# Second cross attention of a Perceiver kernel: order of its score matmuls, of its transposition queue and of its last weight loads

## The chip, the core and the metric

The program runs on one core of one Trainium2 chip. A core has five engines that run side by side and wait for each other through semaphores: TensorE (matmuls, with its weight loads), VectorE, ScalarE, GpSimd and SyncE (SP), which here does nothing but issue DMAs. The metric is the device time of one execution in microseconds (us). The median of three runs is 1493.2 us, between 1490.7 and 1496.46.

## What is computed

The kernel is two layers of a Perceiver: in each, 64 latents per batch entry (8 entries, 256 wide) attend to a context of 1601 rows of 192, then to themselves, and then pass a mixture of experts. The change lies in the cross attention of the second layer:

```python
xn = layer_norm(x, g_x, b_x)                  # 8 x 64 x 256
cn = layer_norm(context, g_c, b_c)            # 8 x 1601 x 192
q = (xn @ Wq).reshape(B, N, H, DH).transpose(0, 2, 1, 3)     # 16 heads of 64
k = (cn @ Wk).reshape(B, M, H, DH).transpose(0, 2, 1, 3)
v = (cn @ Wv).reshape(B, M, H, DH).transpose(0, 2, 1, 3)
attn = softmax(einsum('bhid,bhjd->bhij', q, k) * DH ** -0.5, axis=-1)
out = einsum('bhij,bhjd->bhid', attn, v)
return out.transpose(0, 2, 1, 3).reshape(B, N, INNER) @ Wo
```

## The kernel before

`stage_l1_cross` has three blocks. The first makes the queries and folds the key weights into them, so that scores are taken straight against the normalised context, and readies the context of batch entry 0. The second is the loop, and most of the stage: `STEPS` = 64 steps, 8 for each of the 8 batch entries (below: batches), each step for 128 of a batch's 1024 query rows. The third turns the results, multiplies by the value weights `wvA` and `wvB`, and by `wo`.

The loop, step t:

- TensorE takes the scores of t in two halves of the keys, 1024 and 577 (`score`, L2826 to L2841). The keys lie in 13 tiles of 128, the last of which has 65. Each half is five passes with parts of the query (`qAh` twice, `qAl` and `qSB` with 128 rows, `q5` with 64), each pass two matmuls: 512 and 512 columns in the first half, 512 and 65 in the second. Then it weighs the context with the exponentials of step t-2 (`weigh`, 39 matmuls of some 193 columns, L2852 to L2855). Scores of t, then weighing of t-2: that is its program order.
- VectorE takes the maximum of each half (L2907), makes the shift from both (L2911), and splits the 32-bit exponentials into a high and a low half of 16 bits (`lo_half`, L2916).
- ScalarE makes the exponentials twice, in 32 and in 16 bits (L2892, L2893).
- SP transposes the exponentials through DMA (`turn_exps`, L2803): 16 blocks of 128x128 for the first half of the keys, 10 for the second, into `eT`, of which there are two. Where TensorE weighs, it waits for them.

Beside this the context of the next batch is made ready, tile by tile: moments on VectorE (`stage0`), the root on GpSimd, the norm on ScalarE two steps later (`norm`), the split on VectorE (`stage2`), and the transposition of the tile by SP (`turn_tile`, L2680, three blocks of 128x128). `coming_tiles(t, later)` says which of the 13 tiles have their turn in step t; in the kernel before these are 3, 3, 2, 3 and 2 tiles in five steps, and for SP these are steps 2 to 6 of a batch (counted from 0). After tile 6 and after tile 12 SP loads a part of the context of the batch after next (`load_context`, L275, 672 and 576 KB). At the first step of a batch TensorE waits, ahead of each half of the scores, for the last two tiles of that half: 6 and 7, and 11 and 12.

All DMAs of the stage are issued by SP, in its program order; a wait of SP holds back all that stands behind it. In the loop, SP issues in each step the second exponentials of t-1, then the tiles with a load behind tile 6 and tile 12, then the first exponentials of t.

The value weights and `wo` are loaded at the beginning of the third block, and behind them the weights of the next stage (`coming.load`).

Of the kernel before, what the change touches and what calls it, by code (L numbers as in the profile page):

```python
# [10 lines left out]
F32 = mybir.dt.float32  # L11
F16 = mybir.dt.float16
# [5 lines left out]
P = 128  # L18
B, N, D = 8, 64, 256
# [3 lines left out]
M, CD = 1601, 192  # L23
KT = -(-M // P)
MP = KT * P
TAIL = M - (KT - 1) * P
CB = CD - P
# [45 lines left out]
class Core:  # L73
# [23 lines left out]
    def sem(self, name):  # L97
        self.sems.append(self.nc.alloc_semaphore(name=name))
        return self.sems[-1]
# [154 lines left out]
class L1CrossWeights:  # L254
# [18 lines left out]
    def load_context(self, sp, j, part):  # L273
        tiles = slice(0, self.SPLIT) if part == 0 else slice(self.SPLIT, KT)
        sp.dma_start(self.raw[:, tiles, :], self.core.dram["c_ctx"][j, :, :].rearrange("(n p) k -> p n k", p=P)[:, tiles, :])\  # L275
            .then_inc(self.raw_loaded[part], 16)
# [2279 lines left out]
def stage_l1_cross(core, ready, coming, after):  # L2556
# [10 lines left out]
    nc, d = core.nc, core.dram  # L2567
    DH = 64
    W = H * DH
    PR = H // 2  # L2570
    HN = H * N
    G = HN // P
    VW = CD + 1
    SCALE = float(DH) ** -0.5
    halves = [slice(0, N), slice(N, P)]
# [7 lines left out]
    STEPS = B * G  # L2583
# [7 lines left out]
    LO = ONE + VW  # L2591

    with ExitStack() as ctx:
        sb = lambda name, shape, dt=F32, to=ctx: to.enter_context(nc.sbuf_tensor(f"l1x_{name}", shape, dt))
        sem = lambda name: core.sem(f"l1x_{name}")

        aA, aB = sb("aA", [P, B, G, P]), sb("aB", [P, B, G, CB])
        gcol, bcol, gscale = sb("gcol", [P, 2]), sb("bcol", [P, 2]), sb("gscale", [P, 2])
        lctx = ctx.enter_context(ExitStack())
        lsb = lambda name, shape, dt=F32: sb(name, shape, dt, lctx)  # L2600
        qAh, qAl = lsb("qAh", [P, B, HN], F16), lsb("qAl", [P, B, HN], F16)
        qSB = lsb("qSB", [P, B, HN], F16)
        q5 = lsb("q5", [DH, B, HN], F16)
        w_loaded = sem("w_loaded")
# [35 lines left out]
        gscaled = sem("gscaled")  # L2640


        c16 = lsb("c16", [P, 2, KT, LO + CB + CD], F16)
        ch, cl = c16[:, :, :, 0:LO + CB], c16[:, :, :, LO + CB:LO + CB + CD]
        ct = ready.ct

# [17 lines left out]
        shifted, weighed, rdenned, out_taken = sem("shifted"), sem("weighed"), sem("rdenned"), sem("out_taken")  # L2664
# [7 lines left out]
        def turned_tile(eng, n):  # L2672
            if n >= 0:
                eng.wait_ge(turned[n % 2], 16 * (n // 2 + 1))

        def turn_tile(sp, j, m):
            nth = j * KT + m
            turned_tile(sp, nth - 2)
            sp.wait_ge(c_lo.sem, c_lo.at(j, m))
            sp.dma_start(ct[:, j % 2, m, :].rearrange("p (c k) -> p c k", k=P), c16[:, j % 2, m, HI:HI + 3 * P],  # L2680
                         transpose=True).then_inc(turned[nth % 2], 16)
# [5 lines left out]
        with ExitStack() as pctx, nc.Block() as block:  # L2687
# [6 lines left out]
            @block.sync  # L2694
            def _(sp):
                for columns, name in ((gcol, "L1_xattn_g_c"), (bcol, "L1_xattn_b_c")):
                    values = d[name].rearrange("(k o) -> k o", o=1)
                    sp.dma_start(columns[:, 0:1], values[0:P, :]).then_inc(w_loaded, 16)
                    for half in halves:
                        sp.dma_start(columns[half, 1:2], values[P:CD, :]).then_inc(w_loaded, 16)  # L2700

                sp.wait_ge(q_done, PR)
                for m in range(KT):
                    turn_tile(sp, 0, m)
                    if m in (SPLIT - 1, KT - 1):
                        load_context(sp, 1, 0 if m < KT - 1 else 1)
# [81 lines left out]
        with ExitStack() as pctx, nc.Block() as block:  # L2788
            bank = lambda what, n: pctx.enter_context(nc.psum_tensor(f"l1x_{what}_loop", [P, n, 512], F32))
            psS, psO = bank("psS", 6), bank("psO", 2)  # L2790

            coming_tiles = lambda t, later: [m for m in range(KT) if m * 5 // KT == t % G - later] if t < STEPS - G else []
            block_of = lambda m, lo: m + 8 * lo if m < 8 else 16 + m - 8 + (KT - 8) * lo
            scores_of = lambda u: psS[:, u % 3 * 2:u % 3 * 2 + 2, :].rearrange("p c n -> p (c n)")[:, 0:KEYS[u % 2]]

            @block.sync
            def _(sp):
                def turn_exps(t, h):
                    first, blocks = 16 * h, ROOM[h] // P * 2
                    sp.wait_ge(e_split, 2 * t + h + 1)  # L2800
                    if t >= 2:
                        sp.wait_ge(weighed, t - 1)
                    sp.dma_start(eT[t % 2][:, first:first + blocks, :],  # L2803
                                 e16[h][t % 2][:, :, :].rearrange("p a n -> p (a n)"),
                                 transpose=True).then_inc(e_turned[h][t % 2], 16)

                for t in range(STEPS):
                    j = t // G + 1
                    if t:
                        turn_exps(t - 1, 1)  # L2810
                    for m in coming_tiles(t, 2):
                        turn_tile(sp, j, m)
                        if j + 1 < B and m in (SPLIT - 1, KT - 1):
                            load_context(sp, j + 1, 0 if m < KT - 1 else 1)
                    turn_exps(t, 0)
                turn_exps(STEPS - 1, 1)

            @block.gpsimd
# [5 lines left out]
            @block.tensor  # L2824
            def _(pe):
                def score(t, h):  # L2826
                    u, b, cols = 2 * t + h, t // G, slice(t % G * P, (t % G + 1) * P)
                    if t % G == 0:
                        for m in (HALF[h][-2], HALF[h][-1]):
                            turned_tile(pe, b * KT + m)  # L2830
                    if u >= 3:
                        pe.wait_ge(exped, u - 2)
                    passes = ((qAh, 0, P), (qAh, 2 * P, P), (qAl, 0, P), (qSB, P, P), (q5, P, DH))
                    for i, (q, x, rows) in enumerate(passes):
                        for c in range(2):
                            ms = HALF[h][4 * c:4 * c + 4]
                            keys = P if ms[-1] < KT - 1 else TAIL
                            ins = pe.matmul(psS[:, u % 3 * 2 + c, 0:len(ms) * keys].rearrange("p (n k) -> p n k", k=keys),  # L2838
                                            q[0:rows, b, cols], ct[0:rows, b % 2, ms[0]:ms[-1] + 1, x:x + keys],
                                            start=(i == 0), stop=(i == len(passes) - 1))  # L2840
                    ins.then_inc(scored, 1)  # L2841

                def weigh(t):
                    s, ps = t // G % 2, psO[:, t % 2, :]
                    if t >= 2:
                        pe.wait_ge(out_taken, t - 1)
                    for h in range(2):
                        pe.wait_ge(e_turned[h][t % 2], 16 * (t // 2 + 1))
                        for m in HALF[h]:
                            keys = P if m < KT - 1 else TAIL  # L2850
                            hi, lo = [eT[t % 2][0:keys, block_of(m, k), :] for k in range(2)]
                            pe.matmul(ps[:, 0:VW], hi, ch[0:keys, s, m, ONE:LO], start=(m == 0), stop=False,  # L2852
                                      skip_group_check=True)
                            pe.matmul(ps[:, 1:VW], hi, cl[0:keys, s, m, :], start=False, stop=False, skip_group_check=True)  # L2854
                            ins = pe.matmul(ps[:, 0:VW], lo, ch[0:keys, s, m, ONE:LO], start=False, stop=(m == KT - 1),  # L2855
                                            skip_group_check=True)
                    ins.then_inc(weighed, 1)

                for t in range(STEPS + 2):
                    if t < STEPS:  # L2860
                        score(t, 0)
                        score(t, 1)
                    if t >= 2:
                        weigh(t - 2)
# [84 lines left out]
                        lo_half(t, 0)  # L2949

        lctx.close()
        wo, wvA, wvB = sb("wo", [P, PR, D]), sb("wvA", [P, W]), sb("wvB", [P, W])
        aTA, aTB = sb("aTA", [P, 2, 2, B, N]), sb("aTB", [P, 2, 2, B, N])
        outT = sb("outT", [P, PR, TOK])
        wv_loaded, wo_loaded = sem("wv_loaded"), sem("wo_loaded")


        JOBS = [(kind, g) for p in range(G // 2) for kind, g in (("A", 2 * p), ("B", 2 * p), ("A", 2 * p + 1))]
# [4 lines left out]
        with ExitStack() as pctx, nc.Block() as block:  # L2963
# [3 lines left out]

            @block.sync
            def _(sp):
                sp.dma_start(wvA[:, :], d["L1_xattn_Wv"][0:P, :]).then_inc(wv_loaded, 16)  # L2970
                for half in halves:
                    sp.dma_start(wvB[half, :], d["L1_xattn_Wv"][P:CD, :]).then_inc(wv_loaded, 16)
                sp.dma_start(wo[:, :, :], d["L1_xattn_Wo"].rearrange("(c p) n -> p c n", p=P)).then_inc(wo_loaded, 16)
                coming.load(sp)

            @block.gpsimd
# [255 lines left out]
```

## Time and profile before

| | |
|---|---|
| median of three runs | 1493.2 us |
| the profiled execution | 1495.99 us, its span 1494.1 us |
| mean granted TensorE clock | 0.949 |
| TensorE matmuls busy | 1309.9 us (88% of the span) |
| VectorE, ScalarE, GpSimd busy | 955.5, 810.1, 324.3 us |
| the loop of the second cross attention | about 621 to 1119 us of the span |

Times of rows are microseconds from the start of the span. The engines are PE (TensorE matmuls), PEld (its weight loads), DVE (VectorE), ACT (ScalarE), POOL (GpSimd) and SPq (the DMA issues of SyncE). The chain of work that ended last is spread thinly over the whole program, so the loop is read from its waits and its timeline. The granted clock of TensorE has two levels here, 1.00 (2.4 GHz) and 0.50 (1.2 GHz); a figure between is a mean over a stretch.

### The profile page before, as it was taken

The numbers are of one execution on the slowest core, as the hardware profiler recorded it, in microseconds if no ns is written. First come the engines' busy times: TensorE is split into PE (matmuls) and PEld (weight loads), VectorE is DVE, ScalarE is ACT, GpSimd is POOL, SyncE is SP. The second block draws the span as 40 slices with busy tenths as digits, with TensorE's granted clock in tenths as the row PEclk, the third lists the DMA queues.
The fourth block names the chain that finished last, engine by engine and source line by source line (L and its number), as shares of the span: only waits on it lengthen the run. The fifth ranks groups of instructions, "written<-read, shape, count | busy, mean of one in ns | idle before, by whom it ended". The sixth has DMA issues, their size and how long they took to land. (4 is left out here: it accounts for less than half of the span.)

```text
span 1494.1 us, 37281 instructions
## 1 busy us (share of the span) xinstructions
PE 1309.9 (88%) x14952; PEld 951.5 (64%) x14952; DVE 955.5 (64%) x2183; ACT 810.1 (54%) x1343; POOL 324.3 (22%) x566
## 2 busy tenths in 40 slices
PE   6999999978877887899998988989988889956798
PEld 4787878854654774365666665656664447746697
DVE  6566766644667755876776767757542256668864
ACT  5776666734336523685775856758542144434422
POOL 3223232212321001143251432514000131110000
PEclk9999999998998999999999999999998899988999
DMA  5112412001125420377879777886865110305300
GB/s 142 54 54 62 155 45 57 7 4 34 29 100 164 140 92 6 80 146 145 164 137 175 140 144 164 138 164 130 143 115 169 42 29 15 114 29 201 125 2 16
DMA packets 316038, 144.68 MB, mean 97 GB/s; under 512 B 269544, under 2 KB 297516, under 8 KB 315868
## 3 DMA queue, kind: packets, MB, share of 16 engines
q1 hardware_dynamic: 315868, 142.30, 41.2%
q8 instruction: 121, 1.98, 0.6%
q14 instruction: 49, 0.40, 0.1%
HBM read 71.86 MB, written 0.52 MB: 48 GB/s over the span
## 5 line engine op out<-in xcount | busy, mean ns | idle before, releaser
L2907 DVE TENSOR_REDUCE l1x_tops<-l1x_psS_loop 128x1 f32<-128x1024 f32 (+1 forms) x128 | 126.4, 987 | 67.0 <-PE l1x_psS_loop L2838 66.1
L2892 ACT ACTIVATE y<-l1x_psS_loop,l1x_minus_top 128x1024 f32<-128x1024 f32 x64 | 71.3, 1114 | 136.9 <-DVE l1x_minus_top L2911 103.2
L2852 PE MATMUL l1x_psO_loop<-l1x_c,region 128*128 128x193 f16 (+1 forms) x416 | 107.6, 259 | 19.5 <-DMA region<-l1x_e 19.5
L2916 DVE TENSOR_TENSOR l1x_e<-y,l1x_e 128x1024 f16<-128x1024 f32 x64 | 78.3, 1223 | 62.7 <-ACT l1x_e L2893 62.7
L716 ACT ACTIVATE l0x_e<-l0x_psS,l0x_rn 128x1024 f32<-128x1024 f32 x104 | 110.7, 1111 | 11.8 <-PE l0x_psS L579 9.5
L2838 PE MATMUL l1x_psS_loop<-region,l1x_qAh 128*128 128x512 f16 (+1 forms) x512 | 109.5, 336 | 5.2 <-ACT l1x_e L2893 3.2
L2852 PE MATMUL l1x_psO_loop<-l1x_c,l1x_eT 128*128 128x193 f16 (+1 forms) x416 | 103.4, 249 | 9.6 <-DMA l1x_eT<-l1x_e 9.6
L2855 PE MATMUL l1x_psO_loop<-l1x_c,region 128*128 128x193 f16 (+1 forms) x416 | 107.3, 258 | 0.0
L2854 PE MATMUL l1x_psO_loop<-l1x_c,region 128*128 128x192 f16 (+1 forms) x416 | 107.3, 258 | 0.0
L2855 PE MATMUL l1x_psO_loop<-l1x_c,l1x_eT 128*128 128x193 f16 (+1 forms) x416 | 103.2, 248 | 0.0
L2854 PE MATMUL l1x_psO_loop<-l1x_c,l1x_eT 128*128 128x192 f16 (+1 forms) x416 | 102.9, 247 | 0.0
L2628 POOL TENSOR_SCALAR l1x_minus_mean<-l1x_aggr 128x1 f32<-128x1 f32 x91 | 41.2, 453 | 268.8 <-DVE l1x_aggr L2618 263.8
L491 POOL TENSOR_TENSOR l0x_rn<-l0x_kss,minus_half 128x2 f32<-128x2 f32 x52 | 45.8, 881 | 212.2 <-DVE l0x_kss L773 212.2
L704 ACT ACTIVATE l0x_ksq<-l0x_psP 128x256 f32<-128x256 f32 x104 | 39.9, 383 | 83.7 <-PE l0x_psP L552 82.8
L579 PE MATMUL l0x_psS<-l0x_qb,l0x_kh 64*128 64x256 f16 x832 | 77.1, 270 | 0.0
L2838 PEld LDWEIGHTS l1x_psS_loop<-region,l1x_qAh 128*128 128x128 f16 x512 | 39.5, 98 | 57.4 <-issue 30.3
L2893 ACT ACTIVATE l1x_e<-l1x_psS_loop,l1x_minus_top 128x1024 f16<-128x1024 f32 x64 | 70.8, 1107 | 0.0
L2631 POOL TENSOR_TENSOR l1x_rstd<-l1x_rstd,minus_half 128x1 f32<-128x1 f32 x91 | 64.8, 712 | 7.6
L2838 PE MATMUL l1x_psS_loop<-region,l1x_q 64*128 64x512 f16 (+1 forms) x256 | 65.9, 338 | 0.0
L2838 PE MATMUL l1x_psS_loop<-region,l1x_qSB 128*128 128x512 f16 (+1 forms) x256 | 65.0, 336 | 0.0
L2838 PE MATMUL l1x_psS_loop<-region,l1x_qAl 128*128 128x512 f16 (+1 forms) x256 | 64.7, 335 | 0.0
L2852 PEld LDWEIGHTS l1x_psO_loop<-l1x_c,region 128*128 128x128 f16 (+1 forms) x416 | 42.9, 103 | 28.0 <-issue 27.6
(492 smaller groups left out, 4035.5 us busy)
## 6 DMA issues: line engine op xcount, KB each, us to landing
region<-in_c_l_experts SPq DMA_DIRECT2D x32, 512.0 KB, 4.6
region<-in_c_l_experts SPq DMA_DIRECT2D x36, 384.0 KB, 4.6
region<-in_c_ctx SPq DMA_DIRECT2D x8, 672.0 KB, 4.9
l0x_cA<-in_c_ctxT SPq DMA_DIRECT2D x24, 192.0 KB, 2.5
l0x_cB<-in_c_ctxT SPq DMA_DIRECT2D x48, 96.0 KB, 2.5
region<-in_c_ctx SPq DMA_DIRECT2D x8, 576.0 KB, 4.7
l0x_cA<-in_c_ctxT SPq DMA_DIRECT2D x8, 256.0 KB, 3.0
l0x_cB<-in_c_ctxT SPq DMA_DIRECT2D x16, 128.0 KB, 3.4
```

Of the source, the lines that this page charges most:

```text
L491: pool.tensor_tensor(rn[:, at], kss[:, at], core.minus_half[:, 0:2], ALU.pow).then_inc(rnorms, 1)
L579: ins = pe.matmul(psS[:, g % 2, a, c * HQ * N:(c + 1) * HQ * N], k[part, g % 4, cols], qb[part, g // KT, q, c, :, :].rearrange("p h q -> p ...
L716: act.activation(e32[:, g % 4, :], psS[:, g % 2, :, :].rearrange("p a n -> p (a n)"), ACT.Exp, scale=rn[:, g % 4:g % 4 + 1]).then_inc(expe ...
L2631: pool.tensor_tensor(rstd[:, m:m + 1], rstd[:, m:m + 1], core.minus_half[:, 0:1], ALU.pow)\
L2838: ins = pe.matmul(psS[:, u % 3 * 2 + c, 0:len(ms) * keys].rearrange("p (n k) -> p n k", k=keys), q[0:rows, b, cols], ct[0:rows, b % 2, ms[ ...
L2852: pe.matmul(ps[:, 0:VW], hi, ch[0:keys, s, m, ONE:LO], start=(m == 0), stop=False, skip_group_check=True)
L2854: pe.matmul(ps[:, 1:VW], hi, cl[0:keys, s, m, :], start=False, stop=False, skip_group_check=True)
L2855: ins = pe.matmul(ps[:, 0:VW], lo, ch[0:keys, s, m, ONE:LO], start=False, stop=(m == KT - 1), skip_group_check=True)
L2892: act.activation(e32[h][:, 0:KEYS[h]], ps, ACT.Exp, bias=bias)
L2893: act.activation(e16[h][t % 2][:, 0, 0:KEYS[h]], ps, ACT.Exp, bias=bias).then_inc(exped, 1)
L2907: dve.tensor_reduce(tops[:, t % 2, h:h + 1], scores_of(2 * t + h), AX.X, ALU.max).then_inc(topped, 1)
L2916: dve.tensor_tensor(e16[h][t % 2][:, 1, 0:KEYS[h]], e32[h][:, 0:KEYS[h]], e16[h][t % 2][:, 0, 0:KEYS[h]], ALU.subtract).then_inc(e_split, 1)
```

## The change

Four things are changed in `stage_l1_cross`:

- In the second half of the scores (h = 1) each pass issues the matmul of 65 columns ahead of that of 512.
- `coming_tiles` spreads the 13 tiles over six steps: 3, 2, 2, 2, 2 and 2, for SP steps 2 to 7 of a batch.
- SP issues the first exponentials of t ahead of the tiles and loads of that step, no longer behind them.
- The value weights and `wo` are loaded by SP in step `STEPS - G + 2` = 58, the third step of the last batch, once the batch before is weighed. They go into memory that is free by then: the slot of `c16` of the even batches, and the part of `qAh` of batches 0 to 3; these two are kept open to the end of the stage for it.

```diff
+        qAh, c16 = sb("qAh", [P, B, HN], F16), sb("c16", [P, 2, KT, 2 * CD + CB + 16], F16)
+        free = c16[:, B % 2, :, :].rearrange("p n k -> p (n k)").bitcast(F32)
+        wvA, wvB = free[:, 0:W], free[:, W:2 * W]
+        wo = qAh[:, 0:4, :].rearrange("p b n -> p (b n)").bitcast(F32).rearrange("p (c n) -> p c n", n=D)
+        wv_loaded, wo_loaded = sem("wv_loaded"), sem("wo_loaded")
...
-            coming_tiles = lambda t, later: [m for m in range(KT) if m * 5 // KT == t % G - later] if t < STEPS - G else []
+            coming_tiles = lambda t, later: [m for m in range(KT) if m * 6 // KT == t % G - later] if t < STEPS - G else []
...
                     if t:
                         turn_exps(t - 1, 1)
+                    turn_exps(t, 0)
                     for m in coming_tiles(t, 2):
                         turn_tile(sp, j, m)
                         if j + 1 < B and m in (SPLIT - 1, KT - 1):
                             load_context(sp, j + 1, 0 if m < KT - 1 else 1)
-                    turn_exps(t, 0)
+                    if t == STEPS - G + 2:
+
+                        sp.wait_ge(weighed, STEPS - G)
+                        sp.dma_start(wvA, d["L1_xattn_Wv"][0:P, :]).then_inc(wv_loaded, 16)
+                        for half in halves:
+                            sp.dma_start(wvB[half, :], d["L1_xattn_Wv"][P:CD, :]).then_inc(wv_loaded, 16)
+                        sp.dma_start(wo, d["L1_xattn_Wo"].rearrange("(c p) n -> p c n", p=P)).then_inc(wo_loaded, 16)
...
-                        for c in range(2):
+
+                        for c in (0, 1) if h == 0 else (1, 0):
...
             def _(sp):
-                sp.dma_start(wvA[:, :], d["L1_xattn_Wv"][0:P, :]).then_inc(wv_loaded, 16)
-                for half in halves:
-                    sp.dma_start(wvB[half, :], d["L1_xattn_Wv"][P:CD, :]).then_inc(wv_loaded, 16)
-                sp.dma_start(wo[:, :, :], d["L1_xattn_Wo"].rearrange("(c p) n -> p c n", p=P)).then_inc(wo_loaded, 16)
                 coming.load(sp)
```

## Rows read from the trace of the kernel before

**Rows 1.** The waits of TensorE, 650 to 1050: waiter, releaser, us, times, longest

```profile
PE l1x_psO_loop L2852 <- DMA region<-l1x_e: 19.5, 11, 2.9
PE l1x_psO_loop L2852 <- DMA l1x_eT<-l1x_e: 7.0, 8, 2.2
```

**Rows 2.** The timeline of a step without waits: start, us, instruction

```profile
1099.12 0.26 PE L2852 MATMUL l1x_psO_loop<-l1x_c,region 128*128 128x193 f16 x1
...
1102.40 1.03 PE L2838 MATMUL l1x_psS_loop<-region,l1x_qAh 128*128 128x512 f16 x4
...
1103.70 0.59 PE L2838 MATMUL l1x_psS_loop<-region,l1x_qSB 128*128 128x512 f16 x2
...
1104.04 2.49 SPq L2803 DMA_TRANSPOSE region<-l1x_e  x1
...
1104.23 0.60 PE L2838 MATMUL l1x_psS_loop<-region,l1x_q 64*128 64x512 f16 x2
...
1104.76 0.67 PE L2838 MATMUL l1x_psS_loop<-region,l1x_qAh 128*128 128x512 f16 x4
...
1105.51 0.41 PE L2838 MATMUL l1x_psS_loop<-region,l1x_qSB 128*128 128x512 f16 x2
...
1105.85 0.42 PE L2838 MATMUL l1x_psS_loop<-region,l1x_q 64*128 64x512 f16 x2
...
1106.20 0.26 PE L2852 MATMUL l1x_psO_loop<-l1x_c,l1x_eT 128*128 128x193 f16 x1
```

**Rows 3.** The timeline of SP, steps 11 to 14: start, us of issue

```profile
717.30 1.88 SPq L2803 DMA_TRANSPOSE l1x_eT<-l1x_e  x1
719.28 1.87 SPq L2803 DMA_TRANSPOSE l1x_eT<-yT  x1
...
738.60 2.63 SPq L2680 DMA_TRANSPOSE region<-l1x_c  x2
741.28 0.57 SPq L275 DMA_DIRECT2D region<-in_c_ctx  x1
741.95 4.02 SPq L2803 DMA_TRANSPOSE region<-l1x_e  x1
```

**Rows 4.** DMA issues (last column: us to landing); whole program, then 735 to 752

```profile
region<-l1x_c SPq DMA_TRANSPOSE x104, 2.4
...
l1x_wo<-in_L_xattn_Wo SPq DMA_DIRECT2D x1, 1024.0 KB, 8.2
...
region<-l1x_e SPq DMA_TRANSPOSE x32, 4.5
...
region<-l1x_e SPq DMA_TRANSPOSE x1, 6.2
```

**Rows 5.** The timeline of TensorE at a batch's border; in brackets its wait

```profile
748.24 0.24 PE L2852 MATMUL l1x_psO_loop<-l1x_c,region 128*128 128x193 f16 x1 [1.96 <-DMA region<-l1x_e]
```

**Rows 6.** Stretches of the loop: length, busy us by engine, granted clock, DMA

```profile
681.00:742.00 61.00, 56.95 (x464) 38.03 (x462) 42.13 (x98) 41.63 (x73) 20.85 (x52) 0.97 0.83 154
...
748.60:752.00 3.40, 3.40 (x24) 3.17 (x22) 1.83 (x4) 3.28 (x4) 2.84 (x7) 0.50 1.22 127
```

**Rows 7.** The end of the stage: timeline, and a stretch with its granted clock

```profile
1120.11 0.35 SPq L2970 DMA_DIRECT2D l1x_wvA<-in_L_xattn_Wv  x1
...
1123.33 0.59 SPq L2973 DMA_DIRECT2D l1x_wo<-in_L_xattn_Wo  x1
...
1128.77 1.97 PE L3008 MATMUL l1x_psV_end<-l1x_aTA,l1x_wvA 128*64 128x512 f32 x4 [4.92 <-DMA l1x_wvB<-in_L_xattn_Wv]
...
1137.91 1.08 PE L3012 MATMUL l1x_psV_end<-l1x_aTB,l1x_wvB 64*64 64x512 f32 x4
...
1128.80:1137.60 8.80, 8.80 (x28) 4.12 (x28) 1.53 (x2) 1.92 (x3) 0.00 (x0) 0.50 1.04 406
```

**Rows 8.** A long wait of TensorE in another stage, and the clock behind it

```profile
436.91 1.49 PE L1120 MATMUL l0a_psS<-ident,l0a_e 128*66 128x128 f32 x6 [5.87 <-DVE l0a_e L1316]
...
434.60:441.20 6.60, 4.29 (x19) 3.56 (x20) 5.03 (x9) 1.83 (x3) 0.00 (x0) 0.50 0.00 0
```

## What the change would do, forecast from these rows

> **What bounds the kernel now.** I read the change first and looked only at the stretch that it touches. In the 400 us from 650 to 1050, the middle of the loop of the second cross attention, TensorE waits for one thing alone: a transposed block of exponentials that has not landed, 19.5 us in 11 waits for one buffer and 7.0 us in 8 for the other, 26.5 us together [rows 1]. Otherwise matmuls follow each other without a pause. So the loop is bound by TensorE, and by the queue of SP where TensorE waits.
>
> A step without waits lasts 1106.20 - 1099.12 = 7.08 us, from the first weighing matmul of one step to that of the next [rows 2]. I call T(t) the moment at which SP issues the first exponential transposition of step t; where SP is idle this is when VectorE has finished the low half. In [rows 2] T(62) = 1104.04, while the scores of step 63 begin at 1102.40 for the first half of the keys and at 1104.76 for the second. So **the second half of the scores of step t+1 starts at T(t) + 0.7**. The transposition lands 4.5 us after its issue [rows 4]; the weighing that reads it starts two steps on, which is T + 9.3 (1102.40 + 3.80 + 7.08 = 1113.28, with 3.80 the length of the scores, 1106.20 - 1102.40): 4.8 us of slack.
>
> The waits come from SP's time. Back to back, the two transpositions of a step cost about 1.9 us each, since the issue at 717.30 is followed at 719.28 and that one is over at 721.15; a context tile costs 2.63 / 2 = 1.3 us; a context load costs 0.6 us and makes the transposition behind it take 4.02 instead of 1.9 [rows 3] and land 6.2 us after its issue instead of 4.5 [rows 4]. Thirteen tiles and two loads are 16.9 + 5.4 = 22.3 us; in five steps SP also issues 5 x 3.8 = 19 us of exponentials: 41.3 us of work in 5 x 7.08 = 35.4 us. The debt of 6 us exceeds the slack of 4.8, and the last two or three steps of a batch wait; the last of these waits is 1.96 us in the batch shown [rows 5].
>
> Such a wait also costs clock. At 748.6 to 752.0, right behind the 1.96 us, the granted clock is 0.50, that is 1.2 GHz instead of 2.4, and TensorE, busy all the while, does half the work: 3.4 x 0.5 = 1.7 us lost. The stretch 681 to 742 has 0.97, which is (1 - 0.97) x 61 = 1.8 us, one such drop; of the eight stretches of 61 us from 620 on, five are like it [rows 6]. Five drops are 8.5 us. **The loop loses 26.5 + 8.5 = 35.0 us**, the most that a better order on SP could win.
>
> At the end of the stage TensorE waits 4.92 us for the value weights, whose issue begins only at 1120.11, and then runs at 0.50 from 1128.8 to 1137.6 [rows 7].
>
> **The change part by part.** (1) *Six steps, with the tiles behind the exponentials.* The steps with tiles now have 3, 2, 2, 2, 2, 2 tiles, and in each SP issues the second exponentials of t-1, the first of t, the tiles, and then a load if there is one. A step with two tiles costs SP 1.9 + 2.6 + 1.9 = 6.4 us, under 7.08, so no debt grows but for the three-tile step (0.6 us, made good in the next) and the two steps with a load, 6.4 + 0.6 + 2.1 = 9.1 us each, 2.0 of debt that shrinks by 0.7 a step. That is inside the 4.8 us of slack: the 35.0 us of waits and clock inside the batches go. What is late next in the loading step is the second block of exponentials, now behind the load: issued at T + 5.0, landing at T + 11.2 to 11.5, wanted at T + 11.3, when the first 24 weighing matmuls are done. I take 0.3 us in six batches, 1.8 us.
>
> But the last two tiles, 11 and 12, now go out in the last step of a batch, and behind the transposition of that step, which waits for VectorE's split. TensorE wants them for the second half of the very first scores of the next batch, at T(7) + 0.7. SP needs 1.9 us for the exponentials and 1.3 for tile 11, and tile 12 lands 2.4 us after its issue [rows 4]: T(7) + 5.6 without debt. Debt left from the load three steps earlier is 2.0 - 2 x 0.7 = 0.6. So TensorE stands **4.9 us without debt, 5.5 us with it**, with the weighing of step 6 queued behind the wait on its engine, and VectorE's maxima and ScalarE's exponentials waiting for TensorE. Before, tile 12 went out a step earlier. There are seven batch borders; the last has no load ahead of it: 6 x 5.5 + 4.9 = 37.9 us. No other work on TensorE can cover this, as the engine works in program order.
>
> For the clock after such a wait the nearest row is another stage's: a wait of 5.87 us until 436.91, with 0.50 granted to 441.2 [rows 8], so 4.3 us at half speed, 2.1 us lost. Ends: 1.7 us (3.4 us at half speed, [rows 6]) and 4.4 us (8.8 us, [rows 7]). I take 2.1, as its wait is the most alike: 7 x 2.1 = 14.7. The loop now loses 37.9 + 14.7 + 1.8 = 54.4 us instead of 35.0: **+19.4 us**.
>
> (2) *The short score matmul first.* In the second half of the keys each pass has 512 columns and 65. In [rows 2] three such pairs take 1105.51 - 1104.76 = 0.75, 0.25 a pair, which is the columns alone, so a weight load is hidden even by the short one. Only the change between passes of 128 rows and of 64 rows costs something, and it costs the same behind a long matmul (1104.23 - 1103.70 = 0.53 for two, against 6 in 1.30, 0.43 for two: 0.10) as behind a short one (1105.85 - 1105.51 = 0.34 against 0.25: 0.09). The order then changes nothing: 0. No row shows the new order, so the bounds are the two such changes beside this half won or lost in each of 64 steps, 2 x 0.095 x 64: -12 and +12 us.
>
> (3) *The end's weights in the last batch.* The wait of 4.92 us goes. Then 8.8 us at half speed would have been 4.4 us at full: a group of four value matmuls took 1.97 us there and 1.08 right after [rows 7]. TensorE is busy through it, and what feeds it, the first three copies out of PSUM, is done by then: I take 4.1 us, ends 0 (if the clock falls all the same) and 4.4. Sum: -9.0 us.
>
> Four loads, 2 MB, now stand in SP's queue in the third step of the last batch, right behind the first exponentials of that step. Their wait for the weighing of batch 6 costs nothing, since that weighing is ahead of this step's scores on TensorE. Queued behind them is the second block of exponentials of the step. Before, the loads took from 1120.11 until the last landed at 1123.33 + 8.2 = 1131.5 [rows 4, 7], 11.4 us. From T + 1.9 this is T + 13.3, and a transposition behind a load lands some 2 us after it (6.2 - 4.5 = 1.7): T + 15.3, where T + 11.3 was wanted. One wait of 4.0 us, with 1.7 of clock: +5.7. Ends: 0, if the transposition is not held, and 8.4 (6 + 2.4). I take 5.7, because a load of 576 KB does hold the one behind it. The Trainium skill (DMA: Bandwidth & Descriptors, section on the anatomy of one DMA) puts a transfer at about 2 us and its bytes at 436 GB/s; by that 2 MB would be through in 6.8 us, the exponentials would arrive in time, and the sum would be 5.7 us lower. The trace's 11.4 us for the same loads speaks against it.
>
> **Sum.** 19.4 + 0 - 9.0 + 5.7 = +16.1 us. The profiled execution took 1495.99 (span 1494.1 and 1.9 around it), which gives 1512.1. It stands 2.8 us over the median of 1493.2; on the median's scale the forecast is **1509**.
>
> **The rivals.** *A, not slower: the border costs little.* The whole change turns on the price of a border. If it is 6.3 us or less, seven of them (44.0) are paid by the 35.0 and the 9.0, and the change is not slower. With no debt and 3.4 us of half clock a border is 4.9 + 1.7 = 6.6: 46.2 - 35.0 - 9.0 = +2.2, with the weights holding nothing up: 1495. For: the six steps have little debt. Against: every wait over 4 us that I read has more than 3.4 us of low clock behind it [rows 7, 8].
> *B, the clock stays low longer*, 8.8 us as at 1128.8 [rows 7]: 7 x 2.3 = 16 us more, 1525. Against: behind that wait TensorE had stood or paused several times before.
> *C, the weights are hidden:* the second exponentials pass or land in time, 5.7 us less: 1504. By the skill's figure above this is what should happen; the 11.4 us of the trace make it the less likely.
> *D, faster:* the short matmul first takes away both row changes of its half (-12) and A holds besides: 1483. Against: the change costs the same behind either length [rows 2].
> That tile 12 is not late at all would need SP to issue it ahead of the split, which the program's order excludes.
>
> **How the numbers follow.** Chances: forecast 0.45, C 0.18, B 0.14, A 0.15, D 0.08. A measurement tells about 0.5% from no change, 7.5 us: slower than 1500.7 are the forecast, B and C, 0.77; A is the same, 0.15; D is faster, 0.08. The range reaches from A, with half of what the reorder could win (1490), to B (1526), and so takes in the bounds of the weights; D and the worse half of B are left out. The forecast's own range is 1502 to 1517.
>
> **What would show it.** In the profile of after: seven waits of TensorE on the second half of the scores, each for a context tile's transposition, 5 to 5.5 us; a granted clock of 0.50 right behind each; no wait of 1 us or more for exponentials inside batches 1 to 6; one of about 4 us in the last batch, behind the weights; the end's value matmuls right behind the transposes, without a wait. The forecast is wrong if these borders show under 4 us, if waits for exponentials stay, or if a score pass of the second half lasts other than 1.44 us.

## The result and the profile after

The changed kernel takes 1539.59 us (median of 4 runs, 1535.45 to 1541.27) against 1494.53 of the kernel before beside it: a ratio of 1.030, 95% interval 1.027 to 1.033. It is slower, as forecast, but by 45 us where 16 were forecast, and outside the range of 1490 to 1526.

The page of the kernel after, its span and TensorE's row:

```profile
span 1537.5 us, 37281 instructions
## 1 busy us (share of the span) xinstructions
PE 1323.5 (86%) x14952; PEld 955.0 (62%) x14952; DVE 956.4 (62%) x2183; ACT 811.2 (53%) x1343; POOL 325.1 (21%) x566
```

The waits of TensorE in the kernel after, 650 to 1110 (waiter, releaser, us, times, longest):

```profile
PE l1x_psS_loop L2852 <- issue: 44.5, 7, 7.2
PE l1x_psO_loop L2866 <- DMA region<-region: 12.6, 7, 2.9
PE l1x_psO_loop L2866 <- DMA l1x_eT<-yT: 1.4, 3, 0.7
```

Before there were two groups of waits, for first exponentials, 26.5 us [rows 1]. These are gone. In their place stand seven waits of the scores, one at each batch border (the profile names no releaser, "issue"; in all seven the trace has tile 12's transposition landing 0.1 us before the wait ends), and ten for second exponentials (`region<-region`, `l1x_eT<-yT`). How they come about is read from SP, steps 10 to 15, in the second batch, and step 58, where the weights are loaded:

```profile
713.05 1.86 SPq L2809 DMA_TRANSPOSE region<-l1x_e  x1
715.01 5.50 SPq L2686 DMA_TRANSPOSE region<-l1x_c  x3
720.60 1.36 SPq L2809 DMA_TRANSPOSE region<-region  x1
722.06 2.16 SPq L2809 DMA_TRANSPOSE l1x_eT<-l1x_e  x1
724.31 2.92 SPq L2686 DMA_TRANSPOSE region<-l1x_c  x2
...
728.78 2.07 SPq L2809 DMA_TRANSPOSE region<-l1x_e  x1
730.94 3.45 SPq L2686 DMA_TRANSPOSE region<-l1x_c  x2
734.44 0.57 SPq L275 DMA_DIRECT2D region<-in_c_ctx  x1
735.11 2.53 SPq L2809 DMA_TRANSPOSE region<-region  x1
737.73 3.04 SPq L2809 DMA_TRANSPOSE l1x_eT<-l1x_e  x1
...
744.91 1.92 SPq L2809 DMA_TRANSPOSE region<-l1x_e  x1
...
752.22 2.55 SPq L2809 DMA_TRANSPOSE l1x_eT<-l1x_e  x1
754.86 2.52 SPq L2686 DMA_TRANSPOSE region<-l1x_c  x2
...
1119.61 1.93 SPq L2809 DMA_TRANSPOSE region<-l1x_e  x1
1121.59 0.99 SPq L2825 DMA_DIRECT2D l1x_c<-in_L_xattn_Wv  x1
1122.64 1.14 SPq L2827 DMA_DIRECT2D l1x_c<-in_L_xattn_Wv  x2
1123.82 0.59 SPq L2828 DMA_DIRECT2D l1x_qAh<-in_L_xattn_Wo  x1
1124.51 6.05 SPq L2809 DMA_TRANSPOSE region<-region  x1
```

The step with three tiles runs from 713.05 to 722.06, 9.0 us of SP where a step without waits lasts 7.08; it is the longest of seven such steps, and the others take 7.6 to 8.9. The two-tile step behind it takes 6.7, the step with the first load 737.73 - 728.78 = 8.95, the next two 7.2 and 7.3. VectorE's split of the last step, in its timeline:

```profile
749.35 1.23 DVE L2930 TENSOR_TENSOR l1x_e<-y,l1x_e 128x1024 f16<-128x1024 f32 x1 [1.38 <-ACT l1x_e L2907]
```

It ends at 750.58. SP issues the transposition 1.6 us later (752.22), and the two tiles from 754.86 on. This lateness of SP behind the split is its debt. TensorE's timeline: the second half of an ordinary score, a wait inside the batch, the border, the wait in the last batch, and the stage's end:

```profile
713.69 0.67 PE L2852 MATMUL l1x_psS_loop<-region,l1x_qAh 128*128 128x65 f16 x4
...
714.44 0.41 PE L2852 MATMUL l1x_psS_loop<-region,l1x_qSB 128*128 128x65 f16 x2
714.78 0.42 PE L2852 MATMUL l1x_psS_loop<-region,l1x_q 64*128 64x65 f16 x2
715.13 0.26 PE L2866 MATMUL l1x_psO_loop<-l1x_c,l1x_eT 128*128 128x193 f16 x1
...
740.62 0.26 PE L2866 MATMUL l1x_psO_loop<-l1x_c,region 128*128 128x193 f16 x1 [1.98 <-DMA region<-region]
...
758.60 0.64 PE L2852 MATMUL l1x_psS_loop<-region,l1x_qAh 128*128 128x65 f16 x2 [7.20 <-issue]
...
1134.19 0.26 PE L2866 MATMUL l1x_psO_loop<-l1x_c,region 128*128 128x193 f16 x1 [3.14 <-DMA region<-region]
...
1171.73 1.09 PE L3002 MATMUL l1x_psR_end<-ident,l1x_aA 128*128 128x128 f32 x8 [0.67 <-ACT l1x_aTA L3060]
1172.78 1.08 PE L3016 MATMUL l1x_psV_end<-l1x_aTA,l1x_c 128*64 128x512 f32 x4
1173.79 1.08 PE L3020 MATMUL l1x_psV_end<-l1x_aTB,l1x_c 64*64 64x512 f32 x4
```

At the border TensorE stands for 7.20 us where it waited 1.96 before [rows 5]. At the end the value matmuls follow the transposes without a wait, at 1.08 us a group; before, they waited 4.92 and took 1.97 [rows 7]. Two stretches of the loop (length, busy us by engine, granted clock, DMA) show the clock behind a border's wait and behind a wait inside a batch:

```profile
758.60:763.10 4.50, 4.50 (x22) 2.62 (x23) 1.60 (x5) 0.74 (x1) 0.00 (x0) 0.50 0.89 204
...
811.00:814.30 3.30, 3.30 (x10) 0.96 (x7) 0.17 (x1) 2.42 (x7) 0.00 (x0) 0.50 0.56 111
```

Where the time went, in both traces: the loop, from its first matmul to its last, grew from 498.0 to 546.1 us (+48.0), the end of the stage, from there to the next stage's first matmul, shrank from 60.4 to 50.9 (-9.5), and the stages around it, whose instructions are the same, differ by +4.9.

### The profile page after: what moved, and what is told of

Its sections match the earlier page's. It is cut to its first block and busy times, and to the rows that moved or that the text cites. A ratio compares the mean times of both kernels' runs of the same rounds, so it can differ in the third digit from the quotient of the medians.

```text
span 1537.5 us, 37281 instructions
## 1 busy us (share of the span) xinstructions
PE 1323.5 (86%) x14952; PEld 955.0 (62%) x14952; DVE 956.4 (62%) x2183; ACT 811.2 (53%) x1343; POOL 325.1 (21%) x566
## 5 line engine op out<-in xcount | busy, mean ns | idle before, releaser
L2852 PE MATMUL l1x_psS_loop<-region,l1x_qAh 128*128 128x512 f16 (+1 forms) x512 | 115.2, 349 | 49.7 <-issue 44.5
L2635 POOL TENSOR_SCALAR l1x_minus_mean<-l1x_aggr 128x1 f32<-128x1 f32 x91 | 54.7, 601 | 311.2 <-DVE l1x_aggr L2625 307.0
L716 ACT ACTIVATE l0x_e<-l0x_psS,l0x_rn 128x1024 f32<-128x1024 f32 x104 | 110.7, 1111 | 11.8 <-PE l0x_psS L579 9.5
L2852 PE MATMUL l1x_psS_loop<-region,l1x_qAl 128*128 128x512 f16 (+1 forms) x256 | 68.3, 350 | 0.0
L2852 PE MATMUL l1x_psS_loop<-region,l1x_qSB 128*128 128x512 f16 (+1 forms) x256 | 68.1, 349 | 0.0
L1638 PE MATMUL l1f_psH<-l1f_gh,l1f_wh 128*128 128x128 f16 x240 | 48.7, 237 | 12.4 <-DVE l1f_gl L1819 12.4
```

Of the source, the lines that this page charges most:

```text
L716: act.activation(e32[:, g % 4, :], psS[:, g % 2, :, :].rearrange("p a n -> p (a n)"), ACT.Exp, scale=rn[:, g % 4:g % 4 + 1]).then_inc(expe ...
L1638: ins = pe.matmul(psH[:, s, i, kk * P:(kk + 1) * P], part(w, j, k, slice(col, col + P)), x[:, j % 2, c, :], start=(c == 0 and a == 0), sto ...
L2635: pool.tensor_scalar(minus_mean[:, m:m + 1], aggr[:, m, 0:1], -1.0, None, ALU.mult).then_inc(meaned.sem, 1)
```

## The experiments

Each ratio stands against the kernel before, run on the same chip. The quoted text of each run is what was expected of it before it ran.

**Long matmul in front again.**

```diff
-                        for c in (0, 1) if h == 0 else (1, 0):
+                        for c in range(2):
```

> The changed kernel with the long score matmul in front again, all else as changed. Theory (the border of a batch is what costs): no difference, since a second-half score pass lasts 1.445 us after the change and 1.440 before it; 64 x 0.005 = 0.3 us, so 1539 against 1539.6. Rival (the order of the two matmuls costs): the change between 64-row and 128-row passes would show the difference, up to 12 us less, 1528.

1536.14 us, ratio 1.027 (1.025 to 1.030), which overlaps the changed kernel's. The borders wait 43.9 us instead of 44.5. The order of the two matmuls does not make the loss.

**Tiles first in every step.**

```diff
                     if t:
                         turn_exps(t - 1, 1)
-                    turn_exps(t, 0)
                     for m in coming_tiles(t, 2):
...
+                    turn_exps(t, 0)
```

> The changed kernel with SP's order of before: in each step the tiles and loads ahead of the first exponentials, still over six steps. Theory (tiles 11 and 12 are late because they stand behind the transposition of the last step, which waits for the split): the seven border waits, 44.5 us, fall to under 1 us each, and the clock that falls behind them, 15 us, is not lost; the waits inside batches, 13.7 us, shrink too as a tile no longer stands right behind sixteen blocks: about 1475 to 1485, under the kernel before. Rival (six steps are too late whatever the order): the borders keep 3 us or more each, and the time stays over 1505.

1501.43 us, ratio 1.0057 (1.0033 to 1.0082). TensorE's waits, 640 to 1110:

```profile
PE l1x_psS_loop L2852 <- issue: 18.9, 6, 4.9
PE l1x_psO_loop L2866 <- DMA region<-l1x_e: 6.2, 5, 1.9
PE l1x_psO_loop L2866 <- DMA region<-region: 2.5, 1, 2.5
PE l1x_psS_loop L2852 <- DMA region<-l1x_c: 2.4, 1, 2.4
```

The theory missed; of the rival, the waits of 3 us came, and the time did not stay over 1505. The order gives most of the loss back, some 36 us by the ratios, but the borders still wait 18.9 + 2.4 = 21.3 us, 3.0 each. Little of this is the split, which comes only in that step: in this trace SP issues tile 11 as late as 1.2 to 4.5 us after the split of tile 12 has ended, 2.7 in the mean, as it is still busy with what stands ahead. By this 2.7 of the 3.0 us are SP's lateness.

**Tiles first in the last step alone.**

```diff
-                    turn_exps(t, 0)
+                    if t % G < G - 1:
+                        turn_exps(t, 0)
                     for m in coming_tiles(t, 2):
...
+                    if t % G == G - 1:
+                        turn_exps(t, 0)
```

> The changed kernel with the two tiles (and the load) of a batch's last step alone put ahead of the first exponentials of that step; the other five steps as changed. Theory: the border's part of the loss alone goes, 44.5 us of waits and 15 of clock less a wait of 1 us each: about 1487; the waits inside batches, 13.7 us and two falls of the clock, stay, so it is some 5 to 10 us over the kernel with tiles first in every step. Rival (the place of all tiles matters, the border only collects SP's debt): it gives back under 30 us, 1510 or more.

1514.21 us, ratio 1.014 (1.012 to 1.017), nearer to the rival than to the theory. Its waits in the same stretch:

```profile
PE l1x_psS_loop L2855 <- issue: 27.5, 7, 5.3
PE l1x_psO_loop L2869 <- DMA region<-region: 13.2, 7, 2.6
```

The borders keep 27.5 us, 6.2 more than with tiles first throughout, and the second exponentials their 13 us. Tile 11 goes out 3.7 us in the mean after the split of tile 12, 0.9 later than with tiles first throughout, and seven times that is 6.6. So the border also collects what SP is behind from the steps ahead of it.

**Weights at the end again**, into the same memory.

```diff
-                    if t == STEPS - G + 2:
...
             def _(sp):
+                sp.dma_start(wvA, d["L1_xattn_Wv"][0:P, :]).then_inc(wv_loaded, 16)
...
                 coming.load(sp)
```

> The changed kernel with the value weights and wo loaded at the start of the stage's end again, into the same memory. Theory: the wait of 3.1 us in the last batch and 1.7 us of clock behind it go, and the end's 9.2 us come back: +4.4, about 1544. Rival (the early loads cost more than they bring): 1539.6 or less.

1540.57 us, ratio 1.032 (1.030 to 1.034): not told apart from the changed kernel. In the traces the loop is 4.5 us shorter (541.6 against 546.1) and the end 6.7 longer (57.6 against 50.9), so by the traces the early loads bring some 2 us, too little for the times to show.

**Five steps, exponentials still first.**

```diff
-            coming_tiles = lambda t, later: [m for m in range(KT) if m * 6 // KT == t % G - later] if t < STEPS - G else []
+            coming_tiles = lambda t, later: [m for m in range(KT) if m * 5 // KT == t % G - later] if t < STEPS - G else []
```

> The changed kernel with the tiles over five steps as before (3, 3, 2, 3, 2), all else as changed: exponentials still ahead of the tiles. Theory (the sixth step is what makes the border wait; with tiles first in that step 4.1 and 3.0 us were still waited at each border): tile 12 goes out a step earlier, the border waits of 44.5 us and the clock behind them, 15 us, go; SP's debt grows instead and the second exponentials wait 3 to 4 us a batch: about 1490 to 1500. Rival (the order is what makes the border wait): tiles 11 and 12 still land after T + 0.7 of the last step, waits of 3 us or more at the borders, 1515 or more.

1499.99 us, ratio 1.0053 (1.0030 to 1.0077):

```profile
PE l1x_psO_loop L2866 <- DMA region<-region: 18.1, 12, 2.6
PE l1x_psO_loop L2866 <- DMA l1x_eT<-yT: 12.5, 12, 2.3
PE l1x_psS_loop L2852 <- issue: 3.4, 5, 1.1
```

As the theory had it, the borders keep 3.4 us, and SP's debt is now waited for at the second exponentials, 30.6 us. With the run that put tiles first in every step this makes the four cases of two choices: neither change to SP (the kernel before), the order alone or the sixth step alone (each half a per cent slower, with the weights and the order of the matmuls changed besides), and both (3% slower). **Neither makes the loss; the two together do**, as only then are the last two tiles both in the last step and behind its exponentials.

**Context loads late, in the kernel before.**

```diff
                     for m in coming_tiles(t, 2):
                         turn_tile(sp, j, m)
-                        if j + 1 < B and m in (SPLIT - 1, KT - 1):
-                            load_context(sp, j + 1, 0 if m < KT - 1 else 1)
                     turn_exps(t, 0)
+                    if j + 1 < B and t % G >= G - 2:
+                        load_context(sp, j + 1, t % G - (G - 2))
```

> The kernel before, with one difference: the two context loads of a batch are issued behind the first exponentials of the batch's last two steps, no longer behind tiles 6 and 12. Theory (inside a batch SP's debt makes the waits, and the loads are 5.4 us of it): work in the five tile steps falls from 41.3 to 35.9 us against 35.4, the waits of 26.5 us and the clock of 8.5 behind them mostly go: 1465 to 1475. Rival (the tiles' own traffic makes the waits): under 10 us gained, 1484 or more.

1487.46 us, ratio 0.9962 (0.9941 to 0.9982). The gain is 5 us, not 20 to 30: the waits for first exponentials fall to 9.3 us, but 9.4 us appear for the second ones, which now stand behind a load:

```profile
PE l1x_psO_loop L2852 <- DMA region<-region: 9.4, 6, 2.9
PE l1x_psO_loop L2852 <- DMA l1x_eT<-l1x_e: 6.3, 6, 2.7
PE l1x_psO_loop L2852 <- DMA region<-l1x_e: 3.0, 3, 1.3
```

The time is the rival's, but the runs do not show its cause: 9.4 of the 19.6 us of waits left stand behind a load, not behind tiles.

**Three tiles in flight**, in the changed kernel: a third semaphore, so that SP waits for the tile three before.

```diff
-            turned_tile(sp, nth - 2)
+            turned_tile(sp, nth - 3)
```

> The changed kernel with three semaphores for the tiles' transpositions, so that SP waits for the landing of the tile three before, no longer two before. Theory (the step with three tiles takes 9.0 us of SP instead of the 7.65 that was forecast, since the first tile lands late behind sixteen blocks and the third waits 0.9 us for it): debt at the border is 0.9 less, 7 x 0.9 = 6 us, 1533. Rival (that debt is made good inside the batch before the border): no difference, 1539.

1533.76 us, ratio 1.027 (1.023 to 1.031), which overlaps the changed kernel's. It lies near the theory's 1533, but not for the theory's reason: the borders do not shrink, and the seven three-tile steps take 7.6 to 8.9 us, 8.1 in the mean as in the changed kernel. So the theory falls; and with a semaphore more to wait for the profile names the releaser, a context tile's transposition:

```profile
PE l1x_psS_loop L2852 <- DMA region<-l1x_c: 46.1, 7, 7.3
```

**Late loads and the weights spread**: five steps, tiles first, loads as in the run before last, short matmul first, `wvA` in step 58, the halves of `wvB` in 59 and 60, `wo` behind the last exponentials.

```diff
+                    if t in (STEPS - G + 3, STEPS - G + 4):
+                        half = halves[t - (STEPS - G + 3)]
+                        sp.dma_start(wvB[half, :], d["L1_xattn_Wv"][P:CD, :]).then_inc(wv_loaded, 16)
                 turn_exps(STEPS - 1, 1)
+                sp.dma_start(wo, d["L1_xattn_Wo"].rearrange("(c p) n -> p c n", p=P)).then_inc(wo_loaded, 16)
```

> A version meant to beat both: five steps and the tiles first as before, context loads in the last two steps of a batch, the changed kernel's short matmul first, the two parts of the value weights in three steps of the last batch, a load of 512 and two of 256 KB each behind the first exponentials, and wo behind the last exponentials of all. Theory: the time of the kernel before with late loads, less the 9.2 us of the stage's end, with no wait in the last batch: 1456 to 1466. Rival (a load of 512 KB already holds the exponentials behind it too long): one or more waits of 2 us in the last batch, 1468 or more.

1485.04 us, ratio 0.9945 (0.9922 to 0.9968), over the theory's range; it lies in the rival's, but not for the rival's reason. The last batch has no wait up to its last scores, so the spread weights hold nothing up, and the end lasts 51.2 us. But 13.8 us are waited for second exponentials behind the first load.

**The first load late, in the changed kernel:** loads behind the tiles of the last two steps.

> The changed kernel with the two context loads behind the tiles of a batch's last two steps, instead of behind tiles 6 and 12. Theory (the wait of 1.2 to 2.9 us for the second exponentials in each of six batches, 12.4 us, is the first load's, which stands ahead of them while SP is in debt): these six waits and the two falls of the clock behind them, 3.4 us, go; the first load's 2.7 us of SP now stands one step ahead of the border, whose six waits grow by 1 to 2 us: 1530 to 1536. Rival (the waits are those of the tiles): they stay between 1 and 3 us each.

1536.14 us, ratio 1.028 (1.024 to 1.031):

```profile
PE l1x_psS_loop L2852 <- issue: 58.7, 7, 9.5
PE l1x_psO_loop L2866 <- DMA region<-region: 0.7, 1, 0.7
```

The waits inside batches go, from 14.0 us to 0.7, so they were the first load's. The borders take the same up: 58.7 instead of 44.5. SP's debt is paid in one place or the other.

**Loads behind the second exponentials**, else as the version with spread weights.

```diff
                     if t:
                         turn_exps(t - 1, 1)
+                    if j + 1 < B and t % G == G - 1:
+                        load_context(sp, j + 1, 0)
+                    if t and t % G == 0 and j < B:
+                        load_context(sp, j, 1)
...
-                    if j + 1 < B and t % G >= G - 2:
-                        load_context(sp, j + 1, t % G - (G - 2))
```

> The version with late loads and spread weights, with each context load one place further on: behind the second exponentials of a batch's last but one and last step, so that only the first exponentials of the next step stand behind it, which have a step's time. Theory (what is left there is a wait of 0.6 to 3.0 us for second exponentials behind the first load, 13.8 us in six batches, and some falls of the clock): these go, 10 to 16 us less, 1470 to 1476. Rival (the queue is full whatever stands in it): the wait moves to the first exponentials of the next step and the time stays at 1485.

**1467.80 us, ratio 0.982 (0.978 to 0.985): faster than both kernels**, and a little more than was expected. The waits for second exponentials are gone; of the row below, 2.8 us lie behind the loop's last scores and were there before.

```profile
PE l1x_psO_loop L2868 <- DMA l1x_eT<-l1x_e: 12.7, 15, 2.8
```

## Why the prediction missed

**The border, mechanism right, size short.** The forecast was 37.9 us of waits at seven borders and 14.7 of clock. Measured: 44.5 of waits, 5.4 to 7.2 each, at the place and for the reason named. The clock stays at 0.50 for 3.7 to 4.8 us behind each, in the example 4.5, which the row of another stage [rows 8] had given as 4.3; at half of some 30 us that is 15. The 6.6 us missing are SP's. In the mean of the seven its debt is 1.1 us where 0.5 was forecast, the exponentials take it 2.2 (1.9) and tile 11 takes 1.6 (1.3), from issue to issue; the wait itself begins 0.3 later than forecast. The two borders that came without debt, because waits of 2.8 and 2.9 us inside their batches had put off the split, cost 5.4, where 4.9 was forecast.

**The step that failed** is the sentence "A step with two tiles costs SP 1.9 + 2.6 + 1.9 = 6.4 us, under 7.08, so no debt grows but for the three-tile step (0.6 us, made good in the next)". In the trace of the kernel after, the 22 two-tile steps without a load and ahead of a batch's last take SP 6.6 to 8.4 us, 7.2 in the mean: over a step's time, so that they make nothing good. The term most short is the first exponentials: 2.7 us in the mean, 1.9 to 3.9, where 1.9 was taken. That price came from a row in which they follow context tiles (717.30, behind three tiles from 713.36); in the new order they follow the second exponentials, and behind a load they take 3.0 (737.73). The two tiles take 2.8 (2.6 forecast), the second exponentials only 1.3 (1.9), and SP stands still for 0.1 us between two issues, 0.4 a step, which the sum left out. Three tiles take 4.4 (3.9).

So SP comes into the step with the load 0 to 1.7 us late, where no debt was forecast, and out of it 2.7 to 4.5 late, where 2.0 was; the next step takes nothing off this (3.4 to 4.6, where 1.3 was forecast). At the border the debt is smaller only because TensorE's own wait inside the batch, and the clock behind it, have put off the split: it ends 8.5 to 11.8 us after the one before, where 7.08 is a step. That the third tile's wait for the landing of the first makes the debt was refuted by three in flight; why sixteen blocks are dearer there is open.

**"The 35.0 us of waits and clock inside the batches go"** therefore failed in part. The first exponentials do not wait any more, but the second ones do, 14.0 us instead of 1.8, with two falls of the clock (3.4 us): in the load's step they go out at 735.11, 6.3 us behind the first (728.78) where 5.0 was taken, and the first themselves are behind. That this is the load standing ahead of them while SP is in debt is shown by moving it, which left 0.7 us. These 12.2 + 3.4 us and the border's 6.6 make 22 of the 23 us by which the loop exceeds its forecast (48.0 against 19.4 + 5.7).

**The order of the matmuls: right**, 0 forecast. In the rows a second half lasts 715.13 - 713.69 = 1.44 us, as before, and the run with the old order shows no difference clear of noise.

**The weights: right in both parts.** Forecast: 11.4 us for the four loads in the queue, a wait of 4.0 us and 1.7 of clock. The loads take 11.4 us again, from 1121.59 to the landing of the last, 9.1 us after its issue at 1123.82. The wait is 3.14 us, with 0.50 granted from 1135.3 to 1138.6 behind it; the second exponentials behind the loads hold SP for 6.05 us. The end gives 9.5 us for 9.0 forecast. The Trainium skill (DMA: Bandwidth & Descriptors, section on the anatomy of one DMA) states its 2 us and 436 GB/s for DMAs that GpSimd issues; the prediction's estimate from them, 6.8 us for 2 MB, took them for SP's. The 11.4 us measured on SP's path do not agree with that estimate.

**The rivals.** A, a border of 6.3 us or less, did not come: 44.5 + 15 over seven is 8.5. B had the right side of the forecast but the wrong reason, and was still 15 us short, as the clock came back after 4.5 us, not 8.8. C is refuted by the wait of 3.14 us, D by the run with the old order. The range failed because it took every price of SP's at one value: the bounds held ends for the clock, the weights and the matmuls, and none for the step of SP, on which both the borders and the batches hang.

The remaining 4.9 us of the difference lie in stages with the same instructions. The self-attention behind takes 152.3 to 153.0 us in eight of the traces and 156.2 to 157.7 in four, the changed kernel's and two of its variants', but also that of the kernel before with late loads alone. In three of the four, all but the run with the long matmul in front, the clock granted over this stage is 0.91, against 0.94 or 0.95 in all the others, which is some 4 us of work. What sets it was not tried.

## What to carry to other kernels

In this queue, which issues in order, the place of a transfer was worth more than the number of steps over which the tiles were spread: put what is wanted soonest in front, and each large load behind the transfer that has the most time left, not just later. Before spreading work over more steps, ask when the last piece is wanted: here two choices that cost half a per cent each cost three together, as they put the last piece behind a wait and at the last moment. And price a queue's entry behind the neighbour that it will have in the new order, as a range, with the gap between two issues: a price taken from the old order was short by 0.8 of 2.7 us here.

## What the runs showed that was not expected

A transposition's price on SP depends on what is ahead of it. In the loop of the kernel after, ten blocks took 1.3 to 1.4 us to issue right behind a tile and 2.2 to 3.0 behind a load; sixteen took 1.9 to 4.2 right behind ten, with a median of 2.4; a context tile took 1.2 to 2.0 right behind sixteen, with a median of 1.5. And the self-attention, with the same instructions, came out at one of two lengths, some 4 us apart, in one profile or another.
